# One unit less of lead for the row maxima, units and experts' pieces in pairs, and an end in more banks (an attention and expert block on eight cores)

## The chip, the cores and the metric

The kernel runs on all 8 cores of one Trainium2 chip. Each core computes one quarter of the tokens of one of two sequences; nothing is exchanged between cores. The time is that of the slowest core in device microseconds. The engines are PE (TensorE, matrix products), DVE (VectorE), ACT (ScalarE), POOL (GpSimd) and SP (SyncE, which issues most DMAs).

## The reference

With x of 2 x 2048 x 128:

```
xn   = layernorm(x)
q, k, v = xn Wq + bq, xn Wk + bk, xn Wv + bv            # 16 heads of 8
attn = softmax(q k^T / sqrt(8)) v ; attention = attn Wo + bo
scores = softmax(xn Wg + bg) ; top 2 of 8 experts, val_sum = m1 + m2
for e in 8: inter = xn wi + bi + (xn A_e) B_e            # rank 16, 512 hidden
            out += count_e * val_sum * (relu(inter) wo + bo)
result = x + attention + out
```

## The kernel before, in words

A core owns 512 query tokens and all 2048 keys. x, its normalised form and the parts of K and Q are made first (groups x0 to x3 of 512 tokens). K and Q are cut into three bf16 parts each (high, middle, low); six pairings of parts stand in 48 rows (`kM`, `qM`), written through memory so that each head lies on partitions 0 to 47 and 64 to 111. Such a product of 48 rows uses half of the array, and its two halves run side by side.

The softmax needs each row's maximum before the exponential. A **maxima unit** m (`max_scores(m)`, L837) multiplies 128 queries of one head with 1024 keys into one of two psM bank pairs; DVE reduces it (`maxima`, L570). Eight units make a head. Unit m may be written when unit m-2 is reduced (`pe.wait_ge(m_done, m - 1)`). POOL then takes the larger of two partial maxima (`rowmax`, L411, four of them) and cuts it into three bf16 parts (`cut(h)`, L411 to L422). PE transposes these (`visit(h)`, L853), ACT copies them (`read_rows`, L681), and POOL sends them by two DMAs into rows of `qM` (`send_rows`, L449), so that the **scores** of head h (L893), now of 51 rows with rows of -1 in `kM`, come out less the maximum.

The loop has 128 steps t = 8h + s (16 heads, 8 steps each). In step t PE issues, in order: unit t+16 while there is one (`unit_at`, with STEPS = 8 and LEAD = 8), the two scores 2t and 2t+1, each 128 keys by 512 queries, and the products with V of step t-2 (`products`, L913, eight fp32 matmuls). ACT takes the exponential of each scores bank (L714). The scores go through a ring of three psE banks, from step TAIL on of five, the two psM banks of the second pair being free then. In step 8h+3, behind the products, PE does visit(h+1), and the rows of head h+1 must have landed for scores 16(h+1) in step 8(h+1). After every second head ACT saves the accumulated products (L705) and POOL (`sum_groups`, L435 and L441) adds their groups; the last but one pair is done by DVE.

Ahead of the loop, from 25 us on, PE alternates units 0 to 15 with the experts' pieces of the list EXPERTS, one of each per turn k, in program order: `base(f)` (xn wi, L771), `fill("am0")` (transposes, L752), `low_rank(n)` (the rank-16 term of chunk f and expert choice s, ORDER[n], L862), `second(f)` (hidden chunk times wo, L869). All pieces are fp32 over all 128 rows. `visit(0)` comes in turn FIRST_VISIT = 10, behind the piece. ACT applies the ReLU (L688) to each low_rank; POOL adds the two choices of a chunk (`hidden(f)`, L426). POOL's program order is hidden(0), cut(0), send_rows(0), hidden(1) to hidden(3), cut(1), additions for x and biases, the sum y_tok (L462), send_rows(1), and then cut and send for each head. The fourth `second` stands in step Y_STEP = 1, and ACT reads its result y scaled by `vs` per token (L697, four instructions) behind the exponentials of that step; products start only when y is read.

DVE's program order ahead of the units is statistics and `normalise(g)` (L506) of x0 to x3, with `low_part` (L515) of the K and Q groups behind; low_part(0,0) stands ahead of normalise(3). `take_part` (L789) is PE's subtraction of a part, L638 and L643 are ACT's high and middle parts.

At the end PE projects the head pairs (L921) token tile by token tile, with one-instruction warm-ups (`warm`, L778), and the last pair with the matrices `end_w` (L952 and L955, `even_bank` and `odd_bank`, four token tiles j). DVE takes reciprocals (L606) and adds (L609), ACT scales the odd ones (L728), POOL adds (L477), and two DMAs store.

Of the kernel before, what the change touches and what calls it, by code (L numbers as in the profile page):

```python
# [23 lines left out]
ALU = mybir.AluOpType  # L24
ACT = mybir.ActivationFunctionType
# [3 lines left out]
P = 128  # L29
D = 128  # L30
# [8 lines left out]
GT = G // P  # L39
# [3 lines left out]
FC = F // P  # L43
# [19 lines left out]
STEPS = KT // 2  # L63
# [1 line left out]
NBLK = 2 * GT  # L65
NMAX = H * NBLK
G_ORDER = (0, NG, 1, 2, 3)
LEAD = 8
VISIT = 3
FIRST_VISIT, ROWS_BEHIND = 10, 4  # L70
NEB = 3
WARM, WARM_AGAIN = 18, 3
Y_STEP = 1
# [53 lines left out]
def program(nc, io):  # L127
    with ExitStack() as ctx:
# [88 lines left out]
        r_ready, even_ready, odd_ready = (sem(n) for n in ("r_ready", "even_ready", "odd_ready"))  # L217
        out_ready, out_stored = sem("out_ready"), sem("out_stored")

        ORDER = [(0, 0), (1, 0), (0, 1), (2, 0), (1, 1), (3, 0), (2, 1), (3, 1)]  # L220

# [10 lines left out]
        def share(t, q):  # L234
# [2 lines left out]

        tiled = lambda t: t.rearrange("p (a c) -> p a c", a=GT // NQ)
        out_bank = [psM[:, 0, i, :].rearrange("p (j d) -> p j d", j=GT) for i in range(2)]
        even_bank = [psE[:, j % 2, j // 2 * 2 * D:j // 2 * 2 * D + D + 2] for j in range(GT)]  # L240
        odd_bank = [(psE[:, 2, :], psM[:, 1, 0, :])[j % 2][:, j // 2 * D:j // 2 * D + D] for j in range(GT)]


        EXPERTS = [("base", 1), ("fill", "am0"), ("fill", "am1"), ("low_rank", 0), ("low_rank", 1), ("base", 2), ("low_rank", 2),
                   ("base", 3), ("low_rank", 3), ("low_rank", 4), ("low_rank", 5), ("second", 0), ("low_rank", 6), ("second", 1),
                   ("low_rank", 7), ("second", 2)]
        bank_of, bank_after = ring_order()

        def ring(n):
# [113 lines left out]
        def _(pool):  # L363
# [42 lines left out]
            def cut(h):  # L406

                i = h % 2
                for qt in range(GT):
                    pool.wait_ge(m_done, NBLK * h + GT + qt + 1)  # L410
                    pool.tensor_scalar(rowmax[:, i, qt:qt + 1], pmax[:, i, qt, 0:1], pmax[:, i, qt, 1:2], None,  # L411
                                       ALU.max).then_inc(rowmax_ready, 1)
                pool.wait_ge(rowmax_ready, GT * (h + 1))
                if h >= 2:
                    pool.wait_ge(visited, h - 1)
                pool.tensor_copy(m_parts[:, i, 0, :], rowmax[:, i, :]).then_inc(cut_step, 1)
                pool.wait_ge(cut_step, 3 * h + 1)
                pool.tensor_tensor(m_rest[:, i, :], rowmax[:, i, :], m_parts[:, i, 0, :], ALU.subtract).then_inc(cut_step, 1)
                pool.wait_ge(cut_step, 3 * h + 2)
                pool.tensor_copy(m_parts[:, i, 1, :], m_rest[:, i, :]).then_inc(cut_step, 1)  # L420
                pool.wait_ge(cut_step, 3 * h + 3)
                pool.tensor_tensor(m_parts[:, i, 2, :], m_rest[:, i, :], m_parts[:, i, 1, :], ALU.subtract).then_inc(cut_ready, 1)  # L422

            def hidden(f):
                pool.wait_ge(z_read, ORDER.index((f, 1)) + 1)
                pool.tensor_tensor(hT[:, f, :], hs[f % 2][0][:], hs[f % 2][1][:], ALU.add).then_inc(h_ready, 1)  # L426
# [17 lines left out]
            def send_rows(h):  # L444

                pool.wait_ge(m_rows_ready, h + 1)
                for half in range(2):
                    r = HALF * half + DOTS
                    pool.dma_start(qM[r:r + NPART, h, :].rearrange("n (t q) -> n t q", q=P),  # L449
                                   m_rows[h % 2][:]).then_inc(rows_loaded[h % 2], 16)  # L450

            for f in range(FC):
                hidden(f)
                if f == 0:
                    cut(0)
                    send_rows(0)
            cut(1)
            pool.wait_ge(xob_step, 2)
            pool.tensor_tensor(xob[:], xob[:], bo_tok[:], ALU.add).then_inc(xob_step, 1)
            pool.wait_ge(xob_step, 3)  # L460
            pool.wait_ge(y_read, 1)
            pool.tensor_tensor(y_tok[:], y[:], xob[:], ALU.add).then_inc(y_done, 1)  # L462
            send_rows(1)
            for h in range(2, H):
# [15 lines left out]
        def _(dve):  # L480
# [22 lines left out]
            def normalise(g, among=range(GT)):  # L503
                dve.wait_ge(rstd_ready, g + 1)
                for j in (g * GT + i for i in among):
                    dve.tensor_scalar(xn[:, j, :], x[:, j, :], mv[:, j, 0:1], rstd[:, j:j + 1], ALU.subtract,  # L506
                                      ALU.mult).then_inc(xn_ready, 1)
# [27 lines left out]
            normalise(1)  # L535
            statistics(3)
            normalise(2)
            low_part(0, 0)
            normalise(3)
            low_part(NG, 1)  # L540
            low_part(1, 2)
            dve.wait_ge(bank_read, visit_no["ga1"] + 1)
# [70 lines left out]
        def _(act):  # L613
# [77 lines left out]

            def read_y():

                act.wait_ge(vs_ready, 1)
                act.wait_ge(y_ready, 1)
                for j in range(GT):
                    ins = act.activation(y[:, j, :], y_bank[:, j, :], ACT.Identity, scale=vs[:, j:j + 1])  # L697
                ins.then_inc(y_read, 1)

            def save(p):  # L700

# [31 lines left out]
        def _(pe):  # L733
# [41 lines left out]
            def warm(dst, n):  # L775

                for _ in range(n):
                    pe.matmul(dst[:, 0:P], ident[:], ident[:], start=True, stop=True)  # L778
# [94 lines left out]


            work = {"base": base, "fill": fill, "low_rank": low_rank, "second": second}
            for k in range(max(STEPS + LEAD, len(EXPERTS))):
                if k < STEPS + LEAD:
                    max_scores(k)
                for do, which in EXPERTS[k:k + 1]:
                    work[do](which)  # L880
                if k == FIRST_VISIT:
                    visit(0)

            def scores(n):
                t, half = divmod(n, 2)
# [37 lines left out]
            for t in range(NSTEP):  # L923
                h, s = divmod(t, STEPS)
                if unit_at(t) is not None:
                    max_scores(unit_at(t))
                if t == TAIL:
                    pe.wait_ge(m_done, NMAX)
                scores(2 * t)
                scores(2 * t + 1)  # L930
                if t == Y_STEP:
                    second(FC - 1)
                for u in due_at(t):
                    products(u)
                if s == VISIT and h + 1 < H:
                    visit(h + 1)
                if t in A_AT:
                    project_pairs(*A_AT[t])
            products(NSTEP - 2)
            project_pairs(2, 3)  # L940
            warm(psM[:, 0, 1, :], 1)
            products(NSTEP - 1)
            project_pairs(3, GT)
            warm(psM[:, 1, 1, :], 1)
# [1 line left out]
            for j in range(GT):  # L946
                if j % NQ == 0:
                    pe.wait_ge(last_saved, j // NQ + 1)
                tokens = acc[(PAIRS - 1) % 2][:, j // NQ * P:(j // NQ + 1) * P]
                if j >= 2:  # L950
                    pe.wait_ge(even_ready, j - 1)
                pe.matmul(even_bank[j], tokens, end_w[:, j % NQ, 0:D + 2], start=True, stop=True).then_inc(even_projected, 1)  # L952
                if j >= 2:
                    pe.wait_ge(odd_ready, j - 1)
                pe.matmul(odd_bank[j], tokens, end_w[:, j % NQ, D + 2:], start=True, stop=True).then_inc(odd_projected, 1)  # L955


# [46 lines left out]
```

## Time and profile before

| | |
|---|---|
| median of 3 runs (lowest, highest) | 204.26 us (204.16, 204.94) |
| the profiled execution | 204.11 us |
| its span, first to last instruction, slowest core | 202.3 us (eight cores 201.5 to 202.3) |
| granted TensorE clock, eight cores | 0.995 to 1.000 of full |
| busy in the span: PE, DVE, ACT, POOL | 191.7, 173.4, 163.6, 87.0 us |
| first unit / first scores / last reduction of a unit / last scores | 25.3 / 47.6 / 176.6 / 192.9 us (starts) |
| DVE L570, units' reductions | 128, busy 147.5 us |
| ACT L714, exponentials | 244 + 12, busy 130.1 + 6.9 us |

All times of the profile are microseconds from the first instruction of one execution on the slowest core. The time of an execution is its span and about 1.8 us around it. A busy PE is not one at its peak: ends of matmuls are modelled, so PE can look busy where it waits briefly. A wait in brackets is the idle time of the engine before an instruction and what ended it. PEld is the weight load, which overlaps the matmuls.

### The profile page before, as it was taken

How to read it: one execution, taken by the hardware profiler on the slowest of the kernel's cores; microseconds unless marked ns; L12 is line 12 of the kernel's file. 1: busy time of each engine (PE TensorE's matmuls, PEld its weight loads, DVE VectorE, ACT ScalarE, POOL GpSimd, SP SyncE). 2: the span in 40 equal slices, each digit the busy share in tenths (PEclk: the TensorE clock that was granted, in tenths of full speed). 3: DMA queues.
4: the chain of work that ended last, by engine and by line, in shares of the span. 5: the costliest groups of instructions: out<-in, count | busy, mean ns of one | idle time of the engine just before them, and what ended most of it. 6: DMA issues, size and time to landing. Idle time of an engine off the chain costs nothing.

```text
span 202.2 us, 4881 instructions; the slowest of 8 cores (201.5 to 202.3 us)
## 1 busy us (share of the span) xinstructions
PE 191.7 (95%) x1762; PEld 74.8 (37%) x1763; DVE 173.3 (86%) x222; ACT 163.4 (81%) x328; POOL 87.3 (43%) x230
## 2 busy tenths in 40 slices
PE   6798989999899999999999999999999999999992
PEld 6664832255233333233332333333333333332361
DVE  4668679979799999999999999999999999955432
ACT  3177633335899999999999999999999999999962
POOL 1650294658643455328343732633283346322003
PEclk9999999999999999999999999999999999999999
DMA  6922449970030404132240000000000000000001
GB/s 134 280 75 49 102 129 295 291 197 17 2 102 20 117 5 112 40 101 56 78 98 24 14 5 2 1 18 3 3 5 14 1 1 16 1 0 18 2 3 52
DMA packets 12780, 12.56 MB, mean 62 GB/s; under 512 B 2484, under 2 KB 11668, under 8 KB 12756
## 3 DMA queue, kind: packets, MB, share of 16 engines
q1 hardware_dynamic: 11588, 12.01, 22.2%
q8 instruction: 14, 0.23, 0.5%
q0 software_dynamic: 1024, 0.11, 0.4%
q10 hardware_dynamic: 144, 0.13, 0.2%
q14 instruction: 10, 0.08, 0.1%
HBM read 7.29 MB, written 4.19 MB: 57 GB/s over the span
## 4 chain that ended last, share of the span: by engine, by line
PE 82%; DMA 5%; SPq 3%; ACT 2%; DVE 2%; POOL 2%; issue 2%; POOLq 0%; ACTq 0%; DVEq 0%
PE psO L913 34%; PE psM L837 19%; PE psE L893 15%; PE psE L862 3%; DMA x<-in_x 3%; SPq L298 2%; PE psO L869 2%; PE psE L771 2%; DMA qM<-m_rows 1%; DMA kM<-k_slots 1%; ACT probs L714 1%; PE psO L862 1%; PE psM L761 1%; POOL qM L449 1%; PE psM L921 1%
## 5 line engine op out<-in xcount | busy, mean ns | idle before, releaser
L570 DVE TENSOR_REDUCE pmax<-psM 128x1 f32<-128x1024 f32 x128 | 147.5, 1216 | 5.2 <-PE psM L837 5.1
L714 ACT ACTIVATE probs<-psE 128x512 f32<-128x512 f32 x244 | 130.1, 600 | 4.1 <-PE psE L893 1.3
L913 PE MATMUL psO<-probs,v_aug 128*30 128x256 f32 x1024 | 81.2, 390 | 0.7 <-ACT x L705 0.3
L893 PE MATMUL psE<-qM,kM 51*128 51x512 bf16 x244 | 51.5, 379 | 1.2 <-ACT probs L714 1.1
L837 PE MATMUL psM<-kM,qM 48*128 48x512 bf16 x256 | 49.9, 386 | 0.9 <-DMA kM<-k_slots 0.9
L449 POOL DMA_DIRECT2D qM<-m_rows x32 | 18.8, 586 | 48.2 <-ACT m_rows L681 48.2
L913 PEld LDWEIGHTS psO<-probs,v_aug 128*30 128x30 f32 x1024 | 20.2, 106 | 35.3 <-issue 27.2
L837 PEld LDWEIGHTS psM<-kM,qM 48*128 48x128 bf16 x256 | 12.3, 92 | 52.5 <-issue 44.5
L893 PEld LDWEIGHTS psE<-qM,kM 51*128 51x128 bf16 x244 | 21.7, 94 | 16.0 <-ACT probs L714 9.8
L411 POOL TENSOR_SCALAR rowmax<-pmax 128x1 f32<-128x1 f32 x64 | 17.5, 280 | 20.4 <-DVE pmax L570 19.5
L688 ACT ACTIVATE hs<-psE,w_ffn 128x512 f32<-128x512 f32 x6 | 4.0, 686 | 7.7 <-PE psE L862 4.7
L441 POOL TENSOR_TENSOR sums<-x 30x256 f32<-30x256 f32 x12 | 8.7, 725 | 0.9
L477 POOL TENSOR_TENSOR xn<-xn 128x128 f32<-128x128 f32 x4 | 1.8, 454 | 13.8 <-ACT xn L728 13.8
L426 POOL TENSOR_TENSOR hT<-hs 128x512 f32<-128x512 f32 x4 | 5.1, 1271 | 5.3 <-ACT hs L688 5.3
L778 PE MATMUL psO<-ident 128*128 128x128 f32 x36 | 5.8, 338 | 1.6 <-POOL ident L368 1.6
L714 ACT ACTIVATE probs<-psM 128x512 f32<-128x512 f32 x12 | 6.9, 646 | 0.0
L862 PE MATMUL psE<-amT,w_ffn 128*128 128x512 f32 x12 | 6.8, 644 | 0.0
L620 ACT COPY xnT<-psE 128x512 f32<-128x512 f32 x4 | 2.3, 585 | 5.3 <-PE psE L743 5.3
L497 DVE BATCH_NORM_STATS2 stats<-x 128x6 f32<-128x128 f32 x16 | 3.5, 279 | 3.6 <-DMA x<-in_x 3.6
L391 POOL TENSOR_TENSOR am<-ga,mask 128x512 f32<-128x512 f32 x2 | 2.1, 1058 | 10.2 <-DVE mask L553 6.9
L778 PEld LDWEIGHTS psO<-ident 128*128 128x128 f32 x36 | 5.6, 251 | 1.6 <-POOL ident L368 1.6
L602 DVE TENSOR_TENSOR xn<-psM,y_tok 128x384 f32<-128x384 f32 (+1 forms) x2 | 0.9, 426 | 6.1 <-PE psM L921 6.1
(118 smaller groups left out, 151.0 us busy)
## 6 DMA issues: line engine op xcount, KB each, us to landing
kM<-k_slots SPq DMA_DIRECT2D x32, 96.0 KB, 2.7
qM<-q_slots SPq DMA_DIRECT2D x16, 96.0 KB, 2.7
k_slots<-parts SPq DMA_DIRECT2D x4, 336.0 KB, 3.7
x<-in_x SPq DMA_DIRECT2D x4, 256.0 KB, 5.4
k_slots<-parts SPq DMA_DIRECT2D x4, 224.0 KB, 3.5
w_ffn<-in_w_ffn SPq DMA_DIRECT2D x1, 834.0 KB, 8.7
qM<-m_rows POOLq DMA_DIRECT2D x32, 3.0 KB, 1.7
k_slots<-parts SPq DMA_DIRECT2D x4, 112.0 KB, 3.8
```

The costliest lines, as they stand in the source:

```text
L298: sp.dma_start(dst[rows, a:b, t0:t0 + G], src).then_inc(stored[r][g], 16)
L411: pool.tensor_scalar(rowmax[:, i, qt:qt + 1], pmax[:, i, qt, 0:1], pmax[:, i, qt, 1:2], None, ALU.max).then_inc(rowmax_ready, 1)
L426: pool.tensor_tensor(hT[:, f, :], hs[f % 2][0][:], hs[f % 2][1][:], ALU.add).then_inc(h_ready, 1)
L441: pool.tensor_tensor(share(out[:], q), group(src, q), group(moved[q], q), ALU.add).then_inc(sums_ready, 1)
L449: pool.dma_start(qM[r:r + NPART, h, :].rearrange("n (t q) -> n t q", q=P), m_rows[h % 2][:]).then_inc(rows_loaded[h % 2], 16)
L570: dve.tensor_reduce(pmax[:, h % 2, qt, c:c + 1], psM[:, m % 2, :, :], AX.XY, ALU.max).then_inc(m_done, 1)
L714: act.activation(probs[:, n % NPB, :], ring(n), ACT.Exp).then_inc(exp_done, 1)
L778: pe.matmul(dst[:, 0:P], ident[:], ident[:], start=True, stop=True)
L837: mm = pe.matmul(psM[:, m % 2, half, :], qM[rows, h, qt * P:(qt + 1) * P], kM[rows, h, c * G:(c + 1) * G], start=True, stop=True)
L862: pe.matmul(z_bank(f), lora_b[:, f * P:(f + 1) * P], amT[s][:], start=False, stop=(s == 1), skip_group_check=True).then_inc(z_ready, 1)
L893: pe.matmul(ring(n), kM[rows, h, s * P:(s + 1) * P], qM[rows, h, :], start=True, stop=True).then_inc(scores_ready, 1)
L913: mm = pe.matmul(tiled(psO[32 * g:32 * g + VROWS, 0:HQ]), v_aug[:, key_tile(s, half), h // 2, w0:w0 + VROWS], share(probs[:, (2 * u + half ...
```

## The change

LEAD goes from 8 to 7: 15 units stand in front of the loop and step t issues unit t+15. Ahead of the loop units and pieces go two by two (units 2k and 2k+1, then two pieces); visit(0) comes behind the units of the sixth pair and ahead of its pieces; the third `second` moves into step 0. The order of low_rank and its ReLU changes in one place ((1, 1) ahead of (2, 0)). On POOL, hidden(1) goes ahead of send_rows(0). y is copied by one ACT instruction without scale, and POOL multiplies by vs. normalise(3) goes ahead of low_part(0,0). At the end the first warm-up is left out, the third token tile gets banks of its own, and only the fourth waits for banks to be read.

```diff
-LEAD = 8
+LEAD = 7
-FIRST_VISIT, ROWS_BEHIND = 10, 4
+FIRST_VISIT, ROWS_BEHIND = 5, 4
...
-        ORDER = [(0, 0), (1, 0), (0, 1), (2, 0), (1, 1), (3, 0), (2, 1), (3, 1)]
+        ORDER = [(0, 0), (1, 0), (0, 1), (1, 1), (2, 0), (3, 0), (2, 1), (3, 1)]
...
-        even_bank = [psE[:, j % 2, j // 2 * 2 * D:j // 2 * 2 * D + D + 2] for j in range(GT)]
-        odd_bank = [(psE[:, 2, :], psM[:, 1, 0, :])[j % 2][:, j // 2 * D:j // 2 * D + D] for j in range(GT)]
+        even_bank = [t[:, a:a + D + 2] for t, a in ((psE[:, 0, :], 0), (psE[:, 1, :], 0), (psM[:, 1, 1, :], 0), (psE[:, 0, :], 2 * D))]
+        odd_bank = [t[:, a:a + D] for t, a in ((psE[:, 2, :], 0), (psM[:, 1, 0, :], 0), (psO, 0), (psE[:, 2, :], 2 * D))]
-        EXPERTS = [("base", 1), ("fill", "am0"), ("fill", "am1"), ("low_rank", 0), ("low_rank", 1), ("base", 2), ("low_rank", 2),
-                   ("base", 3), ("low_rank", 3), ("low_rank", 4), ("low_rank", 5), ("second", 0), ("low_rank", 6), ("second", 1),
-                   ("low_rank", 7), ("second", 2)]
+        EXPERTS = [("base", 1), ("fill", "am0"), ("fill", "am1"), ("low_rank", 0), ("low_rank", 1), ("base", 2),
+                   ("low_rank", 2), ("low_rank", 3), ("base", 3), ("low_rank", 4), ("low_rank", 5), ("low_rank", 6),
+                   ("low_rank", 7), ("second", 0), ("second", 1)]
...
-            for f in range(FC):
-                hidden(f)
-                if f == 0:
-                    cut(0)
-                    send_rows(0)
+            hidden(0)
+            cut(0)
+            hidden(1)
+            send_rows(0)
+            hidden(2)
+            hidden(3)
             cut(1)
...
             pool.wait_ge(y_read, 1)
+            pool.tensor_tensor(y[:], y[:], vs[:].unsqueeze(2).broadcast_to([P, GT, D]), ALU.mult).then_inc(xob_step, 1)
+            pool.wait_ge(xob_step, 4)
...
             normalise(2)
+            normalise(3)
             low_part(0, 0)
-            normalise(3)
...
             def read_y():
-                act.wait_ge(vs_ready, 1)
                 act.wait_ge(y_ready, 1)
-                for j in range(GT):
-                    ins = act.activation(y[:, j, :], y_bank[:, j, :], ACT.Identity, scale=vs[:, j:j + 1])
-                ins.then_inc(y_read, 1)
+                act.copy(y[:], y_bank).then_inc(y_read, 1)
...
-            for k in range(max(STEPS + LEAD, len(EXPERTS))):
-                if k < STEPS + LEAD:
-                    max_scores(k)
-                for do, which in EXPERTS[k:k + 1]:
-                    work[do](which)
+            for k in range((STEPS + LEAD + 1) // 2):
+                for m in range(2 * k, min(2 * k + 2, STEPS + LEAD)):
+                    max_scores(m)
                 if k == FIRST_VISIT:
                     visit(0)
+                for do, which in EXPERTS[2 * k:2 * k + 2]:
+                    work[do](which)
...
-                if t == Y_STEP:
-                    second(FC - 1)
+                if t <= Y_STEP:
+                    second(FC - 1 - Y_STEP + t)
...
             project_pairs(2, 3)
-            warm(psM[:, 0, 1, :], 1)
             products(NSTEP - 1)
...
-                if j >= 2:
-                    pe.wait_ge(even_ready, j - 1)
+                if j == GT - 1:
+                    pe.wait_ge(even_ready, 1)
...
-                if j >= 2:
-                    pe.wait_ge(odd_ready, j - 1)
+                if j == GT - 1:
+                    pe.wait_ge(odd_ready, 1)
```

## Rows read from the trace of the kernel before

**Rows 1.** The head of the page.

```profile
span 202.3 us, 4882 instructions; the slowest of 8 cores (201.5 to 202.3 us)
```

**Rows 2.** Windows: us, then busy time (x instructions) by engine, PEclk, DMA, GB/s.

```profile
109.20:118.40 9.20, 9.20 (x105) 2.99 (x104) 9.20 (x9) 8.93 (x18) 5.38 (x15) 1.00 0.04 10
...
177.80:194.40 16.60, 15.64 (x172) 5.11 (x173) 6.36 (x10) 16.34 (x35) 2.21 (x7) 1.00 0.03 7
```

**Rows 3.** Timeline of DVE: start, length, what [idle before <- releaser].

```profile
25.74 1.23 DVE L570 TENSOR_REDUCE pmax<-psM 128x1 f32<-128x1024 f32 x1 [0.29 <-PE psM L837]
...
34.95 1.23 DVE L570 TENSOR_REDUCE pmax<-psM 128x1 f32<-128x1024 f32 x1 [0.15 <-PE psM L837]
...
54.05 123.74 DVE L570 TENSOR_REDUCE pmax<-psM 128x1 f32<-128x1024 f32 x108 [1.16 <-PE psM L837]
```

**Rows 4.** The chain that ended last, one step of the loop.

```profile
102.83 0.32 PE psM L837 x2
103.15 0.22 PE psE L893 x2
103.37 0.57 PE psO L913 x8
```

**Rows 5.** Timeline of ACT: a copy of 128x512.

```profile
28.20 0.59 ACT L624 COPY amT<-psE 128x512 f32<-128x512 f32 x1 [2.12 <-PE psE L752]
```

**Rows 6.** The chain: a piece ahead of L789, a piece ahead of a unit.

```profile
21.41 0.86 PE psO L771 x2
...
34.91 1.05 PE psE L771 x2
```

**Rows 7.** Timeline of the prologue.

```profile
15.31 0.75 DVE L515 TENSOR_SCALAR parts<-psM,w_qk 128x512 bf16<-128x512 f32 x1 [1.73 <-PE psM L789]
...
16.33 0.69 ACT L643 ACTIVATE parts<-psM,w_qk 128x512 bf16<-128x512 f32 x1
...
17.30 0.38 PE L789 MATMUL psM<-parts,minus_bf 128*128 128x512 bf16 x1
```

**Rows 8.** Timeline from 35 to 54 us, all engines.

```profile
35.39 1.27 POOL L426 TENSOR_TENSOR hT<-hs 128x512 f32<-128x512 f32 x1 [2.78 <-ACT hs L688]
...
38.55 0.20 POOL L422 TENSOR_TENSOR m_parts<-m_rest,m_parts 128x4 bf16<-128x4 f32 x1
...
43.52 0.97 PEld L869 LDWEIGHTS psO<-w_ffn,hT 128*128 128x128 f32 x8 [0.46 <-POOL hT L426]
...
48.69 0.39 PE L893 MATMUL psE<-qM,kM 51*128 51x512 bf16 x1 [0.25 <-ACT probs L714]
...
50.27 1.14 ACT L697 ACTIVATE y<-psO,vs 128x128 f32<-128x128 f32 x4 [0.16 <-PE psO L869]
...
51.95 0.39 PE L893 MATMUL psE<-qM,kM 51*128 51x512 bf16 x1 [0.81 <-ACT probs L714]
...
53.62 0.39 PE L837 MATMUL psM<-kM,qM 48*128 48x512 bf16 x2
```

**Rows 9.** DMA issues from 40.8 to 42.3 us.

```profile
qM<-m_rows POOLq DMA_DIRECT2D x2, 3.0 KB, 3.8
```

**Rows 10.** Timeline of the loop: a cut's last instruction, its visit.

```profile
105.69 0.20 POOL L422 TENSOR_TENSOR m_parts<-m_rest,m_parts 128x4 bf16<-128x4 f32 x1
...
108.19 0.09 PEld L853 LDWEIGHTS psO<-ident_bf,m_parts 128*12 128x12 bf16 x1
```

**Rows 11.** Timeline of the end.

```profile
193.80 0.59 ACT L714 ACTIVATE probs<-psE 128x512 f32<-128x512 f32 x1
...
194.52 0.39 PE L778 MATMUL psM<-ident 128*128 128x128 f32 x2
...
196.70 0.39 PE L955 MATMUL psM<-w_end,x 128*128 128x128 f32 x2
...
197.15 0.46 PE L952 MATMUL psE<-w_end,x 128*128 128x130 f32 x2
...
197.65 0.17 DVE L606 RECIPROCAL r_last<-psE 128x2 f32<-128x2 f32 x1 [0.18 <-PE psE L952]
```

## The prediction, as it was put on record

> **What bounds the kernel now.** I read the head of the page first: all eight cores take 201.5 to 202.3 us, so no core is special [rows 1]. The profiled execution took 204.11 us for its 202.3 us of span, 1.8 us outside; the median of the runs is 0.15 us above it. All terms below are differences, so I take them from the median at the end.
>
> Then the groups of instructions and the table by stretches. The loop has 128 steps t; step t issues one maxima unit (t+16, while there are any), two scores, and the products of step t-2. In the middle of the loop PE and DVE are both busy 9.20 of 9.20 us, ACT 8.93 [rows 2]. A modelled PE end can hide waits, so DVE's timeline decides: from 54.05 us 108 reductions stand without a gap for 123.74 us, 1.146 us each (units 20 to 127) [rows 3]. An undisturbed PE step costs 0.32 + 0.22 + 0.57 = 1.11 us [rows 4]. So DVE sets the loop, with PE 3% behind it. After the last unit 15 to 16 steps remain that have no unit; there ACT is busy 16.34 of 16.60 us [rows 2], so two exponentials a step, about 1.05 us, set the pace.
>
> Before the loop, from 25.3 to 47.4 us, PE sets the pace: every unit is alone between two experts' pieces, period 0.32 + 1.05 = 1.37 us [rows 4, 6], and DVE idles 0.15 us before each unit that it then needs 1.23 us for [rows 3]. DVE needs 20 x 1.146 = 22.9 us for units 0 to 19 and has 28.3 us (25.74 to 54.05): 5.4 us of idle can be won there, no more.
>
> **The change, part by part.**
>
> *Order of normalise(3).* DVE now does the four tiles of x3 in the 1.73 us in which it waits for low_part(0,0) [rows 7]. Before, PE's x3 transposes followed these tiles, and the subtraction of the middle part at 17.30 followed the transposes; now that subtraction comes when ACT's middle part is ready (16.33 + 0.69 = 17.02, and 0.03 to be seen by PE). Low_part(0,0) waits for PE anyway and stays at 15.31. Gain 17.30 - 17.05 = 0.25 us (ends: 0 and 0.4), as the chain runs on PE from there to the units.
>
> *Two by two.* A unit alone costs 0.32 us on the chain, but two bf16 groups of this kind in a row cost 0.32 + 0.22 (unit and scores in the loop [rows 4]). A 128x512 piece costs 1.05 us in front of a unit, but 0.86 us in front of an instruction on all 128 rows: piece L771 at 21.41, followed by the bf16 L789 [rows 6]. So a pair should cost 0.32 + 0.22 + 0.86 + 1.05 = 2.45 us in place of 2.74: 0.29 us, seven pairs, 2.0 us. The L771 row also says which switch is paid: fp32 to bf16 on the full array is not; going to the half-array unit is. The Trainium skill (TensorEngine Tiling (Array Packing), Key Properties) has the rule that a change of tiling mode drains TensorE. By it, the number of changes halves and the same 0.29 us falls away; by a price for the type alone, L771's 0.86 could not stand.
>
> Against it: the second unit of a pair needs the bank whose reduction is the last in the queue. Two reductions take 1.15 + 1.23 = 2.38 us of 2.45, so waits are short; walking it through (unit 3 waits for unit 1's reduction about 0.3 us, as units 0 and 1 now start together while base(1) still waits for ACT at about 25.9; later second units 0.05 to 0.1) I take 0.5 us. Net 1.5 us (ends 0 and 2.0).
>
> *Visit of head 0.* POOL does hidden(0) and then the cut: 3.36 us from hidden's start to cut ready (35.39 to 38.55 + 0.20) [rows 8]. hidden(0) needs low_rank(2), which by the walk ends near 33.7, its ReLU 34.5; so the cut is ready at 38.0, and PE comes to the visit at 37.85: cost 0.2 us. The rows' transfer now stands behind hidden(1) (1.27 us) on POOL: issue 39.4, the second at 40.1, landing after 3.8 us as at 41 us before [rows 9], so by about 44.0; the first scores come at 44.5. Nothing, with 0.5 us to spare. In return second(1) no longer waits for hidden(1) behind the send, 0.46 us of idle before [rows 8], of which I count 0.3.
>
> *Pieces moved to the loop.* The front loses a unit (0.32 us) and second(2) (1.1 us); the latter is now in step 0, so PE pays it there, but it covers the wait of scores(3) for the first exponential (the row at 48.69, about 0.4 us with the modelled end [rows 8]). Gains 0.32 and 0.4. By the same walk unit 15, the first of the loop, starts near 44.2, and step 2 near 47.5.
>
> *y.* Four ACTIVATEs, 1.14 us on the chain, become one copy of 128x512: 0.59 us by ACT's copies of that shape [rows 5]. PE's scores at 51.95 wait for exactly this: gain 0.55 us. The scale becomes a POOL instruction, 1.27 us as POOL's other sum of 128x512 (hidden, L426 [rows 8]). POOL's queue behind it: y_tok, send_rows(1), cut(2). Cut(1) is ready near 47.2, xob to 48.5, scale to 49.8, y_tok to 51.1; head 1's rows are ready at 50.8, so the send goes at 51.1, lands by 54.9 even if it takes the 3.8 us of [rows 9], and step 8 comes at 55.0 (4.5 us behind step 4, at 1.11 to 1.146 a step). Hidden; without that cover it would cost up to 1.3 us once.
>
> Sum at step 4: 0.25 + 1.5 - 0.2 + 0.3 + 0.32 + 0.4 + 0.55 = 3.1 us: step 4's PE start goes from 53.62 [rows 8] to 50.5.
>
> *15 in place of 16.* Step 4 now issues unit 19, so unit 20 starts about 50.9 + 1.15 = 52.1 on DVE, 1.95 us earlier than before. From there 108 reductions at 1.146 us as before, so the last unit ends 1.95 us earlier; but it belongs to step 112 and not 111, so one unitless step less follows: another 1.05 us. Together 3.0 us. (Were PE the bound, the 3.1 us would pass through and step 112 would cost 1.11 instead of 1.05: the same within 0.1 us.)
>
> What it puts at risk: the maxima of head h+1 must be cut before the visit in step 8h+3. Before, the cut is ready at 105.69 + 0.20 = 105.89 and PE loads the visit's weights at 108.19 [rows 10]: 2.3 us of slack. One unit's time less leaves 1.15 us; heads in which POOL also sums groups begin the four rowmax later but leave 1.0 us as well, by the same sum. After the last unit: cut ready 1.4 us after its reduction, the visit two to three steps later. Cost 0.
>
> *End.* The 0.22 us warm-up multiplication before the last products goes; the last exponential is done at 193.80 + 0.59 = 194.39 and the multiplication starts at 194.52 [rows 11], so it is on the path: 0.22 us. The third token tile no longer waits for bank reads: the fifth multiplication starts 0.45 us behind the fourth (197.15 - 196.70); without the wait that is about 0.2 us, and DVE's r_last at 197.65 moves by the same 0.2 to 0.26 us [rows 11]; the rest of the chain follows it. Gain 0.48 us (ends 0.2 and 0.5).
>
> Total 3.0 + 0.48 = 3.45 us: 204.26 - 3.45 = 200.8 us.
>
> **Rivals.**
> 1. The pairing saves nothing (the switch is paid per unit, or DVE holds the second unit of each pair for the whole gain). For it: DVE has only 0.07 us to spare per pair. Against: 0.86 and 0.22 us are measured rows. 1.5 us less: 202.3 us.
> 2. The first cut or its rows come late: hidden(0), cut, hidden(1) and the send stand in one queue on POOL, and the transfers of K and Q still fill the DMA engines then (3.8 us to land [rows 9]). If hidden(0) slips 0.9 us or the landing takes 5 us, PE stands at the visit or at the first scores for about 1.1 us: 201.9 us.
> 3. Slower: the shorter lead makes PE wait at every visit. It decides from 1.15 us on; to end over 0.5% slower the 14 visits must cost (3.45 + 1.0) / 14 = 0.32 us each, so cut to visit must take 1.5 us longer than the rows show. At 0.4 us each: 200.8 + 5.6 = 206.4 us.
> 4. The gain of the front is given back: with one unit less ahead the loop's stalls on ACT leave DVE gaps that it did not have. 0.025 us a step over 108 steps: 203.5 us. Against: DVE's queue holds at most two units in either kernel, so the lead does not feed it.
>
> **Chances and range.** Forecast 0.63, rival 1 0.13, rival 2 0.11, rival 3 0.05, rival 4 0.08. The forecast alone spans 199.9 (no waits in the pairs, 0.4 in the prologue, no visit stall) to 201.7 (pairs worth 0.8, no gain in the prologue). The range 199.8 to 202.8 us takes in rivals 1 and 2 and leaves out 3 and 4. About 0.5% (1.0 us) is what this kernel's measurement can tell from no change: faster than 203.24 holds for the forecast and rivals 1 and 2, 0.87; within it rival 4, 0.08; slower 0.05.
>
> **What the profile after would show.** Units 2k and 2k+1 start 0.22 us apart or with a wait on DVE; pairs every 2.45 us; unit 15 near 44.2; the first step's scores without a wait on qM<-m_rows; a copy of y of 0.59 us; DVE without gaps from about 51 us to its last unit's end near 175.8; no wait before the visits (L853); the end multiplications 0.2 us apart up to the sixth. A DVE pace other than 1.146 us, idle time of DVE after 52 us, or PE waiting for POOL at the visits would make the prediction wrong.

## The result, and the profile after

The kernel after takes 201.62 us (median; 201.21 to 202.41), the one before beside it on the same chip 204.27: so the medians lie 2.65 us apart; the ratio over the runs is 0.986 (0.984 to 0.988), 2.9 us faster with an interval of 2.4 to 3.35. The forecast was 200.8, a gain of 3.45. In a second series, on another chip, it took 201.25 (0.985, 0.983 to 0.987). One execution each of experiments 2, 7 and 8, in which the cores of one die had 0.85 to 0.91 of the clock, is left out of the ratios and means.

The head of the page after, with its slowest and its fastest core, answers to [rows 1]:

```profile
span 199.8 us, 4873 instructions; the slowest of 8 cores (197.9 to 199.8 us)
...
core 0: 199.8 us, clock 1.000
...
core 6: 197.9 us, clock 1.000
```

The profiled execution took 201.58 us. Note the spread: 1.9 us between the cores, where before it was 0.8. So I read each core in three parts: when its first unit starts on PE, from there to the end of its last reduction on DVE, and the rest (the tail). Us, worked out from the timelines of all cores of the two profiled executions:

| | before, core 5 (read for the forecast) | before, mean of 8 | after, core 0 (slowest) | after, mean of 8 | forecast gain | gain of the mean |
|---|---|---|---|---|---|---|
| first unit starts | 25.30 | 25.67 | 26.10 | 25.51 | 0.25 | 0.17 |
| to the last reduction's end | 152.49 | 152.08 | 151.11 | 150.81 | 1.70 | 1.27 |
| tail | 24.51 | 24.19 | 22.59 | 22.57 | 1.53 | 1.62 |
| span | 202.3 | 201.9 | 199.8 | 198.9 | 3.48 | 3.06 |

(1.70 is the forecast 1.95 without the 0.25 of the prologue; 1.53 is 1.05 for the step without unit and 0.48 for the end. The three add up to 3.48, which the prediction gave as 3.45.) The mean core gained 3.06 us. The slowest gained 2.5, as core 0 now starts 0.6 us behind the mean and then takes 0.3 us longer than the mean to the last reduction.

DVE's timeline, core 0, answers to [rows 3]:

```profile
26.53 6.97 DVE L573 TENSOR_REDUCE pmax<-psM 128x1 f32<-128x1024 f32 x6 [1.33 <-PE psM L837]
33.88 4.81 DVE L573 TENSOR_REDUCE pmax<-psM 128x1 f32<-128x1024 f32 x4 [0.37 <-PE psM L837]
...
47.82 1.23 DVE L573 TENSOR_REDUCE pmax<-psM 128x1 f32<-128x1024 f32 x1 [0.89 <-PE psM L837]
...
52.41 124.80 DVE L573 TENSOR_REDUCE pmax<-psM 128x1 f32<-128x1024 f32 x109 [0.61 <-PE psM L837]
```

Six reductions stand without a gap where each had one of 0.15 us. The long row has 109 units and begins with unit 19: 124.80 / 109 = 1.145 us each, as before. It ends at 177.21 and nothing interrupts it. The middle of the loop and the stretch behind the last unit look like [rows 2], the latter 1.3 us shorter:

```profile
109.20:118.40 9.20, 9.20 (x103) 3.00 (x100) 9.20 (x9) 8.93 (x19) 4.87 (x14) 1.00 0.03 8
177.20:192.50 15.30, 14.93 (x163) 4.95 (x163) 6.38 (x11) 15.14 (x33) 2.21 (x7) 1.00 0.03 7
```

The chain (what released what) of core 3 over one turn of the pairs answers to [rows 4, 6] (start, length, what):

```profile
30.75 1.05 PE psE L862 x2
31.81 0.86 PE psE L771 x2
32.67 0.54 PE psM L837 x4
33.20 1.07 PE psO L862 x2
```

Two units take 0.54 us, two pieces 1.05 + 0.86: 2.45 us, the forecast sum.

Timeline from 35 to 46 us, core 0, answers to [rows 8]:

```profile
35.91 1.26 POOL L426 TENSOR_TENSOR hT<-hs 128x512 f32<-128x512 f32 x1 [3.54 <-ACT hs L691]
...
39.07 0.20 POOL L422 TENSOR_TENSOR m_parts<-m_rest,m_parts 128x4 bf16<-128x4 f32 x1
...
39.32 0.22 PE L853 MATMUL psE<-ident_bf,m_parts 128*12 128x128 bf16 x1 [0.19 <-POOL m_parts L422]
...
44.19 1.16 PE L869 MATMUL psO<-w_ffn,hT 128*128 128x128 f32 x8
...
45.98 0.39 PE L893 MATMUL psE<-qM,kM 51*128 51x512 bf16 x2 [0.31 <-DMA qM<-m_rows]
```

Hidden(0) to the cut takes 3.36 us, the visit waits 0.19, and second(1) no longer waits; but the first scores wait for the rows of head 0, which the forecast excluded. The landing, answering to [rows 9], is this; for the issue that decides, the chain of the same core has 4.73 us:

```profile
qM<-m_rows POOLq DMA_DIRECT2D x2, 3.0 KB, 4.3
...
41.20 4.73 DMA qM<-m_rows
```

Timeline around y, which answers to [rows 5] and the last rows of [rows 8]:

```profile
49.12 0.58 ACT L698 COPY y<-psO 128x512 f32<-128x512 f32 x1
...
49.85 1.04 POOL L463 TENSOR_TENSOR y<-y,vs 128x512 f32<-128x512 f32 x1 [0.25 <-ACT y L698]
50.31 0.09 PEld L893 LDWEIGHTS psE<-qM,kM 51*128 51x128 bf16 x1 [0.75 <-ACT probs L714]
50.31 0.39 PE L893 MATMUL psE<-qM,kM 51*128 51x512 bf16 x1 [0.25 <-ACT probs L714]
...
51.98 0.39 PE L837 MATMUL psM<-kM,qM 48*128 48x512 bf16 x2
```

The copy takes 0.58 us, the scores behind it wait 0.25 instead of 0.81 (0.56 less; forecast 0.55), the scale on POOL is hidden. A cut in the loop and its visit answer to [rows 10]: 106.57 - 105.39 = 1.18 us of slack (forecast 1.15):

```profile
105.19 0.20 POOL L422 TENSOR_TENSOR m_parts<-m_rest,m_parts 128x4 bf16<-128x4 f32 x1
...
106.57 0.09 PEld L853 LDWEIGHTS psO<-ident_bf,m_parts 128*12 128x12 bf16 x1
```

The end, answering to [rows 11]:

```profile
191.78 0.65 ACT L714 ACTIVATE probs<-psM 128x512 f32<-128x512 f32 x1
...
194.46 0.39 PE L954 MATMUL psM<-w_end,x 128*128 128x128 f32 x2
...
194.69 0.39 PE L951 MATMUL psM<-w_end,x 128*128 128x130 f32 x2
...
195.15 0.16 DVE L609 RECIPROCAL r_last<-psM 128x2 f32<-128x2 f32 x1
```

The fifth multiplication stands 0.23 us behind the fourth (0.45 before). From the end of the last exponential to the third r_last there are 195.15 - 192.43 = 2.72 us; before, 197.65 - 194.39 = 3.26. That is 0.54 less.

What is new stands in front of the units. The first unit on core 0, on core 3, and on core 0 of the kernel before:

```profile
26.10 0.61 PE L837 MATMUL psM<-kM,qM 48*128 48x512 bf16 x4 [0.97 <-DMA kM<-k_slots]
```
```profile
25.20 0.60 PE L837 MATMUL psM<-kM,qM 48*128 48x512 bf16 x4
```
```profile
26.13 0.39 PE L837 MATMUL psM<-kM,qM 48*128 48x512 bf16 x2 [0.70 <-DMA kM<-k_slots]
```

Six of the eight cores wait there after (0.29 to 0.97 us). Five did before (cores 0, 2, 4, 6 and 7, 0.54 to 0.86); cores 1, 3 and 5, and so the one that I had read, had no such wait. From here on K is called late on a core that waits there, and in time on one that does not. The chain of core 0 tells where it comes from: SP hands out the stores of parts of 0.42 us each, but one takes 1.77, and the load at the end of the row lands after 3.04:

```profile
18.31 0.42 SPq L298
...
18.77 1.77 SPq L298
...
22.93 3.04 DMA kM<-k_slots
```

### The profile page after: what moved, and what is told of

Read it like the earlier page. It is cut to its first block, busy times and chain, and to the rows that moved or that the text cites. A ratio compares the mean times of both kernels' runs of the same rounds, so it can differ in the third digit from the quotient of the medians.

```text
span 199.8 us, 4873 instructions; the slowest of 8 cores (197.9 to 199.8 us)
## 1 busy us (share of the span) xinstructions
PE 189.3 (95%) x1760; PEld 75.1 (38%) x1761; DVE 172.9 (87%) x222; ACT 163.0 (82%) x325; POOL 88.3 (44%) x231
## 4 chain that ended last, share of the span: by engine, by line
PE 77%; DMA 6%; SPq 4%; DVE 4%; POOL 3%; ACT 2%; issue 2%; POOLq 0%; DVEq 0%; ACTq 0%
PE psO L913 36%; PE psM L837 18%; PE psE L893 15%; DMA x<-in_x 3%; SPq L298 3%; DMA qM<-m_rows 2%; DVE pmax L573 2%; DMA kM<-k_slots 2%; ACT probs L714 1%; POOL hT L426 1%; PE psM L761 1%; PE psM L921 1%; PE psE L743 1%; PE psM L893 1%; POOL xn L480 1%
## 5 line engine op out<-in xcount | busy, mean ns | idle before, releaser
L837 PE MATMUL psM<-kM,qM 48*128 48x512 bf16 x256 | 49.2, 386 | 1.5 <-DMA kM<-k_slots 1.0
L837 PEld LDWEIGHTS psM<-kM,qM 48*128 48x128 bf16 x256 | 12.2, 92 | 50.3 <-issue 42.3
L862 PE MATMUL psE<-amT,w_ffn 128*128 128x512 f32 x12 | 6.3, 618 | 0.0
```

What stands on the lines that cost most here:

```text
L837: mm = pe.matmul(psM[:, m % 2, half, :], qM[rows, h, qt * P:(qt + 1) * P], kM[rows, h, c * G:(c + 1) * G], start=True, stop=True)
L862: pe.matmul(z_bank(f), lora_b[:, f * P:(f + 1) * P], amT[s][:], start=False, stop=(s == 1), skip_group_check=True).then_inc(z_ready, 1)
```

## The experiments

Twelve kernels. Beside the time each is read by the mean span of its cores over its executions, since the slowest core carries the luck of when x and K arrive. By that mean the kernel before has 201.8 us and the one after 198.8 (198.5 in the second series).

**1. The pairs undone.** Units and pieces one by one, all else as after.

```diff
-            for k in range((STEPS + LEAD + 1) // 2):
-                for m in range(2 * k, min(2 * k + 2, STEPS + LEAD)):
-                    max_scores(m)
-                if k == FIRST_VISIT:
-                    visit(0)
-                for do, which in EXPERTS[2 * k:2 * k + 2]:
+            for k in range(STEPS + LEAD):
+                max_scores(k)
+                for do, which in EXPERTS[k:k + 1]:
                     work[do](which)
+                if k == 2 * FIRST_VISIT:
+                    visit(0)
```

> The changed kernel with units and pieces again one by one ahead of the loop (visit(0) behind the piece of turn 10). Theory of the prediction (each pair saves 0.29 us of PE, less the waits on DVE): the first scores come 1.5 us later from the first unit on, and the time is 202.6 to 203.1 us, as the later transfers of the slow cores are partly absorbed (0.4 us). Rival (the pairing saves nothing): 201.6 us, within 0.3 us of the changed kernel.

Measured: 202.54 us (0.991, 0.989 to 0.994), mean span 199.5. DVE's long row begins with unit 19 in both kernels. It comes 26.9 to 27.0 us behind the first unit's start on PE where K is in time, and 26.6 to 26.7 where K is late (core 4 apart, whose clock fell, see the last section). After, it is 25.8 to 25.9 in either case, if no rows are waited for. Core 7 here, whose first unit starts at 24.74, and core 3 after, with 25.20:

```profile
51.77 124.79 DVE L573 TENSOR_REDUCE pmax<-psM 128x1 f32<-128x1024 f32 x109 [0.61 <-PE psM L837]
```
```profile
51.09 124.80 DVE L573 TENSOR_REDUCE pmax<-psM 128x1 f32<-128x1024 f32 x109 [0.61 <-PE psM L837]
```

So the pairs win a core 1.1 us with K in time and 0.8 with K late. The wait of 0.2 us at the visit of head 0 exists with the pairs alone; without it they are worth 1.3 and 1.0 us (forecast 1.5). As most cores have K late, 0.7 us shows in the mean spans. The medians differ by 0.9, but three of the six executions here have a slowest core of clock 0.989 (202.9 to 203.2 us; the other three take 201.6 to 202.2). DVE's timeline shows the gap at each unit back:

```profile
33.71 1.22 DVE L573 TENSOR_REDUCE pmax<-psM 128x1 f32<-128x1024 f32 x1 [0.15 <-PE psM L837]
35.09 1.22 DVE L573 TENSOR_REDUCE pmax<-psM 128x1 f32<-128x1024 f32 x1 [0.15 <-PE psM L837]
```

That refutes rival 1, by which the pairs save nothing.

**2. The lead of 16 back, all else as after.**

```diff
-LEAD = 7
+LEAD = 8
```

> The changed kernel with LEAD = 8: 16 units ahead of the loop, all else as changed. Theory of the prediction: unit 20 starts on DVE at nearly the same time, but the last unit belongs to step 111, so one more step without a unit follows: 202.6 us, 1.0 us slower than the changed kernel. Rival (the lead itself is worth nothing): 201.6 us. Rival (PE is the bound, not DVE): 201.6 to 201.9 us.

Measured: 201.69 us (0.988, 0.986 to 0.990), mean span 199.0. My expectation was wrong, and my own sum shows why: it priced only the tail. On DVE unit 20 starts 26.2 to 26.3 us behind the first unit with K late, 0.7 earlier than after, as unit 15 is issued ahead of the loop and not in it; the tail is 23.55, 1.0 longer. The net is 0.2 to 0.3 us, and the prediction's terms give just that (0.32 - 1.15 + 1.05 = 0.22). The lead, named first in the title, is a small part of the change.

**3. The lead of 14.**

```diff
-LEAD = 7
+LEAD = 6
...
-            for k in range((STEPS + LEAD + 1) // 2):
+            for k in range((len(EXPERTS) + 1) // 2):
```

> The changed kernel with LEAD = 6: 14 units ahead of the loop, the last piece alone. Tests the prediction's rival 3. The cut was ready 1.15 us ahead of the visit at LEAD = 7, so the slack is 0.0 us now. If PE's 3% of spare time takes up what is missing: unit 20 starts 0.8 us later, the tail is 1.0 us shorter, 201.4 us. If the visits make DVE idle (rival 3 one step further on): 0.1 to 0.3 us a head, 203 to 205 us, with gaps in DVE's row of reductions.

Measured: 201.75 us (0.985, 0.981 to 0.990), mean span 198.8. The slack of the visits is gone, yet DVE has no gaps; the tail is 21.92 (0.65 less, where I had expected 1.0) and unit 20 comes 0.6 later (0.8 expected). The same cut and visit:

```profile
105.06 0.20 POOL L422 TENSOR_TENSOR m_parts<-m_rest,m_parts 128x4 bf16<-128x4 f32 x1
105.31 0.08 PEld L853 LDWEIGHTS psO<-ident_bf,m_parts 128*12 128x12 bf16 x1
```

So rival 3 (waits at the visits) does not bite even here, one unit beyond the change.

**4. The old order of normalise(3).**

```diff
-            normalise(3)
             low_part(0, 0)
+            normalise(3)
```

> The changed kernel with normalise(3) behind low_part(0,0) again. Theory of the prediction (the chain to the first unit runs on PE): 201.9 us, 0.25 us slower. Theory from the trace after (on the slow cores the first unit waits for the transfer of K, 0.97 us on core 0): no change, 201.6 us, the wait for the transfer becomes 0.25 us shorter.

Measured: 201.55 us (0.988, 0.985 to 0.991), mean span 198.8: no difference. On cores where K is in time the first unit stands 9.99 to 10.13 us behind the first low_part, and 9.79 and 9.90 after: the chain on PE is 0.2 us shorter there, near the forecast 0.25. But on the cores that wait for K the waits are 0.17 to 0.46 us here and up to 0.97 after: what the order wins, the transfer takes. On the mean core the first unit stands 10.2 us behind the first low_part here and 10.3 after.

**5. Q's first stores and loads from POOL's queue.**

```diff
+            pool.wait_ge(lo_ready, 2)
+            for a, b in ((0, 3), (3, 5), (5, 6)):
+                src = ...
+                pool.dma_start(io["q_slots"][...], src).then_inc(stored[0][NG], 16)
+            pool.wait_ge(stored[0][NG], 16 * 3)
+            ... # the two loads into qM, and SP skips these five
```

> The changed kernel with the five DMAs of Q that the first heads need (three stores, two loads) issued by POOL in place of SP, so that SP's issues for K come about 2 us sooner. Theory from the trace after (the first unit of the slow cores waits for the transfer of K, and all that follows hangs on it without slack): the first unit starts at 24.7 to 25.2 us on every core, the spread of the cores' spans falls below 1 us, and the time is 200.6 to 201.0 us. Rival (the lateness of the slowest core has another cause): 201.6 us.

Measured: 201.46 us (0.986, 0.984 to 0.988), mean span 199.2. The 200.6 to 201.0 that I expected did not come. SP's six stores of K still stretch over 4.35 us on core 5, and on core 0 one of them still takes 1.85 us, so the long issue is not owed to Q's stores between them. The tail is 0.4 longer. As a test of what K's wait costs the edit is not clean, as it delays something else: POOL's first product of masks (am) comes later behind its DMAs, and DVE's instruction on `sc`, 0.18 us after, takes 0.71 to 1.42 here on every core and ends with that product. Core 0:

```profile
23.06 1.17 DVE L570 SCALAR_TENSOR_TENSOR sc<-mask,sc 128x32 f32<-128x32 f32 x1
23.09 1.07 POOL L402 TENSOR_TENSOR am<-ga,mask 128x512 f32<-128x512 f32 x1
```

DVE's last part of K then comes 0.5 to 1.0 us later, counted from the first. The waits before the first unit are 0.37 to 0.91 us on five cores, and the profile puts them down to that part on cores 0, 3 and 6 and to Q's own load on cores 1 and 7, no longer to K.

**6. K's second group (heads 0 and 1) from POOL's queue.**

```diff
+            pool.wait_ge(lo_ready, 3)
+            for a, b in ((0, 3), (3, 5), (5, 6)):
+                pool.dma_start(io["k_slots"][0:n_row, a:b, G:2 * G],
+                               parts[0:n_row, 1, ...]).then_inc(stored[0][1], 16)
...
+                    pool.dma_start(kM[HALF:HALF + DOTS, 0:2, 0:G], ...).then_inc(k_pool, 16)
```

> The changed kernel with the stores and the load of K's second group for heads 0 and 1 issued by POOL (three DMAs as soon as the part is there, the load ahead of the second am) in place of SP; it is the transfer that the first unit waited for. Theory from the trace after: the first unit starts 9.8 to 9.9 us behind the first low_part on every core, as on cores 3 and 6, where up to 10.8 us were seen; 0.3 to 0.9 us less on the slow cores, so 200.9 to 201.3 us. If POOL's own issues and landings are as slow as SP's, no change: 201.6 us.

Measured: 201.25 us (0.984, 0.980 to 0.987), mean span 198.7. Five cores have no wait any more and start 9.78 to 9.99 us behind low_part; three still wait (0.41 to 0.75). On the mean core the first unit comes 0.4 us sooner behind low_part. The tail is 22.9 us instead of 22.55, and the extra lies behind the issue of the last DMA. What is won in front is lost there, within 0.1 us.

**7. The rows of head 0 sent ahead of hidden(1)**, POOL's order before.

```diff
-            hidden(1)
             send_rows(0)
+            hidden(1)
```

> The changed kernel with send_rows(0) ahead of hidden(1) on POOL again, as before the change. Theory of the prediction: the rows leave about 0.5 us earlier (after the visit and its copy), but hidden(1), the ReLU of (3, 0) and low_rank(7) come later, PE waits about 1.3 us ahead of low_rank(7): 202.5 to 202.9 us. Rival (the rows' landing is what the first scores wait for on every core): up to 0.3 us faster, 201.3 us.

Measured: 203.90 us (0.998, 0.995 to 1.001), mean span 200.8: nearly the whole gain goes. The first scores come 21.15 us behind the first unit (19.45 after). ACT's ReLU waits until hidden(1) has read its buffer, PE's second L862 of a pair for ACT; core 1:

```profile
42.24 1.10 PE L862 MATMUL psE<-amT,w_ffn 128*128 128x512 f32 x2 [1.70 <-ACT hs L691]
```

The prediction had priced this order by the 0.46 us of [rows 8], the wait in the old order of pieces, and my expectation said 1.3; in the new order the same two lines are worth 1.7. On two cores the clock falls on top of it (below).

**8. The new end alone**, in the kernel before.

```diff
-            warm(psM[:, 0, 1, :], 1)
...
-                if j >= 2:
-                    pe.wait_ge(even_ready, j - 1)
+                if j == GT - 1:
+                    pe.wait_ge(even_ready, 1)
... # odd_ready likewise, even_bank and odd_bank as in the change
```

> The kernel before with the change's end alone (no first warm-up, banks of their own for the third token tile, waits only ahead of the fourth). Theory of the prediction: the time from DVE's last unit to the end falls by 0.48 us, to 203.8 us; nothing else moves. Rival (the end hangs on the stores or on POOL): 0.2 us or less.

Measured: 203.92 us (0.996, 0.994 to 0.999), mean span 201.3, 0.5 less; tails of 23.51 to 23.94 instead of 24.05 to 24.51, on the mean core 0.47 less. The forecast 0.48 is borne out.

**9. K's second group from POOL's queue, in the kernel before** (the edit of 6).

> The kernel before with K's second group by POOL. Theory (in the kernel before a late first unit is made good: DVE had 0.66 us of idle ahead of unit 1 where K was in time and 0.16 us where it was late): nothing is gained by an earlier K, 204.3 to 204.6 us with the longer end of 0.3 us. Rival (the wait for K cost the kernel before as much as it costs the changed one): 0.4 to 0.6 us faster, 203.8 us.

Measured: 204.47 us (1.000, 0.999 to 1.001): nothing. Its tail too is 0.3 longer, so at most 0.3 was won in front. This says little on its own: the edit hardly brought K sooner here, as six cores still wait for it (0.25 to 0.83) and the first unit stands 10.4 us behind the first low_part where it stood 10.5. That the kernel before swallows K's lateness is better shown by experiment 1, as the next section says.

**10. The kernel after, again**, without edit, beside 11, 12 and 9.

> The changed kernel once more, unaltered, on the chip of the three runs beside it: 201.6 us, ratio 0.984 to 0.988; from the first unit on the same 150.6 us to the end of the last reduction on every core whose first scores do not wait for rows, and spans that differ by when x arrives and by the wait for K alone.

Measured: 201.25 us (0.985, 0.983 to 0.987), mean span 198.5. On all eight cores 150.6 us from the first unit to the last reduction's end: no core waits for rows here; six wait for K, up to 1.14 us.

**11. w_end loaded later**, to empty the queues around the rows of head 0.

```diff
             load_pair(1)
-            load_w("w_end")
             for l in range(2, len(LOADS)):
                 load_pair(l)
+                if l == 2:
+                    load_w("w_end")
```

> The changed kernel with the 258 KB load of the last pair's matrices moved behind the loads of heads 4 and 5, out of the stretch in which head 0's rows travel. Theory (on some cores the rows of head 0, 4.7 us to land at 41.2 us, hold the first scores by 0.3 to 0.5 us): the rows land sooner and no core waits for them, 201.4 us, up to 0.3 us faster. Rival (the rows land late by K's and Q's transfers ahead of them): no change, 201.6 us.

Measured: 201.06 us (0.985, 0.982 to 0.987), mean span 198.5. Core 0 still has its first scores 0.3 us late, its weights for them waiting 0.40 us for the rows; in 10 no core did. The two kernels are not told apart.

**12. 6 and 11 together.**

> Both: K's second group by POOL and the late load of the last pair's matrices. If both waits are what is missing from the forecast, no core waits ahead of the first unit or the first scores: 201.0 us, of which 0.3 us are the longer end that both kernels with DMAs moved to POOL showed (22.9 us behind the last reduction in place of 22.6). Rival: no faster than the changed kernel, 201.6 us.

Measured: 201.07 us (0.984, 0.983 to 0.986), mean span 198.7. Seven cores still wait for K (0.19 to 1.06), the tail is 22.9. It is the lowest in the list with 11, and both intervals hold the ratio of the unedited kernel beside them. No version was shown to beat the change.

## Why the prediction was right, and where it missed

Us, forecast against found:

- *Pairs*: 1.5 net; 1.3 with K in time and 1.0 with K late (experiment 1). This is the largest term, and it was over-sized. The period of 2.45 is there; what was too small is the 0.5 for the waits of second units on DVE. Core 3's timeline, between the undisturbed row of four and two that are held:

```profile
30.36 0.39 PE L837 MATMUL psM<-kM,qM 48*128 48x512 bf16 x2 [0.16 <-DVE pmax L573]
...
32.60 0.60 PE L837 MATMUL psM<-kM,qM 48*128 48x512 bf16 x4
...
35.05 0.78 PE L837 MATMUL psM<-kM,qM 48*128 48x512 bf16 x4
```

There are 0.3 us at 27.5 (a row of 0.91), 0.33 at 30.36 (0.55 behind its first unit instead of 0.22) and 0.17 at 35.05, 0.8 in all; on core 4, with K late, 0.59, 0.28 and 0.17, 1.04 in all. Taken from 2.0 they leave 1.2 and 1.0.

- *Which side of the switch pays* is not shown: I put the 0.20 us on the piece ahead of a unit, and after, the chain has 0.86 on exactly that piece and 1.05 on the one behind a unit, while by PE's timeline the pieces of a pair start 0.97 and 0.95 apart. The sum is the same either way. The type alone is ruled out on either side, as in the chain before the piece L771 has bf16 on both sides and nothing is added to any of the three:

```profile
21.19 0.22 PE psM L789
21.41 0.86 PE psO L771 x2
22.26 0.43 PE psM L789 x2
```

By the Trainium skill (TensorEngine Tiling (Array Packing), Key Properties) a change of tiling mode drains TensorE. The trace agrees: with half as many changes a pair of turns takes 2.45 us instead of 2.74.

- *Visit of head 0*: 0.2; 0.19.
- *second(1)*: 0.3 gained; its wait is gone. By PE's starts before (43.52 - 42.97, less 0.32) it was 0.23 us; the 0.46 is that of the weight load. The term was sized in the old order of pieces; in the new one the edit guards 1.7 us (experiment 7).
- *y*: 0.55; 0.56 by the wait of the scores. POOL's scale took 1.04 us, not 1.27, hidden. No run undoes this edit alone, nor the move of second(2) into the loop.
- *Lead*: unit 20 on DVE 27.05 us behind the first unit; on core 3 51.09 + 1.145 - 25.20 = 27.04. The prediction never said that the lead itself is worth only 0.2 us; experiments 2 and 3 show a flat optimum: 14, 15 and 16 units lie within 0.2 us of mean span.
- *End and unitless step*: 1.53; 1.5 on the six cores whose tail before was 24.05 to 24.1. Cores 5 and 6, with 24.5 before, gained 1.9, and core 5 is the one that the forecast was read on.
- *Rivals*: 1, 3 and 4 did not come: no gaps of DVE, no waits at visits in the loop.

That the part up to the last reduction was nearly met on a core like core 5 (1.84, forecast 1.70) is in part luck. Core 5 before took 152.49 us for it and the two cores of experiment 1 with K in time 151.7 and 151.8, so all edits but the pairs gained 0.7 there, where their terms add up to 0.4 (0.3 + 0.32 + 0.4 + 0.55 - 1.15). This makes up for the pairs; which of the terms carries the 0.3 is not shown.

**The first step that missed** is the prologue's last clause, "the chain runs on PE from there to the units". It holds on core 5, the slowest, which I had read, and at most on two others; five of eight waited for K already before. On the mean core the first unit starts 0.17 and not 0.25 us earlier, and experiment 4 shows the edit worth nothing in time.

The same lateness explains more. Before, core 5 had 0.66 us of idle on DVE before unit 1, cores 1 and 3 0.46, and the cores with K late 0.16: unit 1 stands behind a piece that waits for ACT's copy anyway, so up to 0.5 us of lateness was absorbed. Accordingly the second part of the table is 152.5 us on core 5, 152.2 on cores 1 and 3 and 151.9 to 152.1 on the others before. After, it is 150.6 to 150.7 whether K was late or not, if no rows are waited for: K's lateness passes through to the end. Against core 5 the gain there is 1.84 us, against a late core 1.27. Experiment 1 shows that it is the pairs that take the absorption away: with them alone undone, the long row again comes 0.3 us sooner behind the first unit on cores with K late (26.6 to 26.7 against 26.9 to 27.0).

**The second step that missed** is "Nothing, with 0.5 us to spare" for the rows of head 0. The issue was where I put it (15.10 us behind the first unit; forecast 15.05), the landing was mis-sized: 3.8 us assumed, 3.5 to 4.6 by cores' medians, and 4.73, 4.48 and 4.94 in the chains of cores 0, 2 and 7. These three waited or came late, by 0.2 to 0.7 us, and core 0, the slowest, with 0.45, was one. That is rival 2 in mechanism, at a fifth to three fifths of its 1.1 us. In experiment 10 it did not occur; in experiment 3 it did on two cores and in 11 on one. So it comes and goes with the execution and is not a fixed cost.

**What adds up**: of 3.48 the mean core got 3.06 (0.08 less at the start, 0.43 less to the last reduction, 0.09 more in the tail). Of the 0.43 the rows are 0.16; the other 0.27 are the lost absorption, 0.41 by the mean of the kernel before against core 5 (152.49 - 152.08), less the 0.14 that core 5's part gained beyond the forecast. In the two profiled executions the slowest core then stands 0.9 us from the mean after and 0.4 before, and the slowest core sets the time. That the kernel after spreads more as a rule is not shown: over all executions it is 0.9 to 1.1 us after and 0.7 to 0.9 before, but two of the nine after have a slowest core of clock 0.991, and without these it is 0.8 to 0.9.

**Left open**: what holds one issue of SP for 1.2 to 2.0 us (it is there before the change, and with Q's stores taken away too); why DVE's short instruction in experiment 5 lasts as long as POOL's product; why kernels with DMAs moved to POOL's queue end 0.3 to 0.4 us later; whether experiment 11 wins 0.2 us; which side of a switch between units and pieces pays.

## What to carry to other kernels

Read the start of the critical stage on every core, not on the slowest alone: a transfer that is late on half of them may be absorbed by an idle gap that the change removes. Price an edit in the order in which it will stand, as the two swapped lines of POOL were priced at 0.46 us by the rows of the old order and cost 1.7 in the new one. Compare a core with its like: a core with K late and one with K in time gain differently from the same edit. Count a lead on both sides, in front of the loop and in its tail; here the two nearly cancel.

## What the runs showed of the hardware

TensorE's clock fell after a wait, at a cost greater than the wait. In experiment 7, core 0 (us, busy time of PE, PEld, DVE, ACT and POOL, granted clock, DMA share, GB/s):

```profile
42.00:43.00 1.00, 0.00 (x0) 0.00 (x0) 1.00 (x2) 0.79 (x2) 0.12 (x1) 1.00 1.09 201
43.00:44.00 1.00, 0.95 (x2) 0.49 (x3) 0.53 (x1) 0.48 (x1) 0.44 (x1) 0.92 0.60 154
44.00:46.00 2.00, 2.00 (x11) 1.65 (x9) 0.00 (x0) 0.69 (x1) 1.70 (x2) 0.50 0.54 173
46.00:48.00 2.00, 2.00 (x13) 1.44 (x14) 1.23 (x1) 0.00 (x0) 0.98 (x4) 0.69 0.00 0
```

PE stood for 1.70 us, and then ran at 0.50, the level of 1.2 GHz, from 44 us into the stretch 46 to 48. Its eight L869 of a piece took 1.92 us there (1.05 on core 1), and the first scores came 22.7 us behind the first unit, 3.3 later than after. Core 4 did the same (22.8). The other six cores had the same wait of 1.70 us and kept 1.00; they lost 1.7. Experiment 1 shows it once more: core 4 waited 1.83 us for K and was the slowest core with 201.3 us. Experiment 2 has the counterpart: core 6 waited 1.92 us for K and kept its clock. Their stretches:

```profile
26.00:28.00 2.00, 2.00 (x6) 0.39 (x4) 1.22 (x1) 0.00 (x0) 2.00 (x2) 0.57 0.20 62
```
```profile
24.00:32.00 8.00, 5.92 (x27) 2.67 (x28) 6.01 (x6) 2.20 (x5) 6.86 (x6) 1.00 0.64 185
```

So on two of the cores a wait of 1.7 us cost 3.3, on six others only itself, and by these rows the length of the wait does not tell which.
